# A decoder layer on one core: the prologue in another order, half of softplus inside units 0 and 1

## The diff under test

- The loads of x and of the first K, Q and V weights move from ScalarE's queue to SyncE's, behind ctx; the channel constants go to ScalarE's. TensorE runs five products of zeros, two ahead of the input projection and three behind it; ScalarE runs one Silu on zeros first.
- The high part of x is made for batch row 0 by ScalarE, and for the others by GpSimd; V's high part is made by VectorE.
- VectorE now reads z: max(z + b, 0), then z - 2 max(z + b, 0), whose exponential with bias b is exp(-|z + b|). The correction is subtracted from max(z + b, 0) ahead of the logarithm, so behind it stand one addition (delta) and one product (du).
- Of the second half, z is read in the prologue; exp, ln(1 + e) and its sums go into unit 0, and delta, du and the start of y into unit 1. ScalarE makes both starts of y.
- GpSimd raises q's mean squares, scales q, and then raises k's. The last V fill of unit 0 and both early fills of batch row 1 move later; one of these fills, and the copies of all three, go into unit 0.

```diff
@@ -223,12 +226,15 @@
             for half in range(2):
                 at = slice(half * 512, (half + 1) * 512)
                 sp.dma_start(ctx_s[:, at], ctxT[:, at]).then_inc(s_ctx[half], 16)
-                if half == 0:
-                    sp.dma_start(chan[:, :, :], channels.rearrange("(c p) n -> p c n", p=P)).then_inc(s_chan, 16)
+            for k in range(KD):
+                sp.dma_start(xT_raw[k], xT[k * P:(k + 1) * P, :]).then_inc(s_x, 16)
+            for x_ in (K, Q):
+                sp.dma_start(wq_raw[:, x_], wkqv[0, x_].rearrange("(k p) n -> p k n", p=P)).then_inc(s_wraw[x_], 16)
             sp.wait_ge(s_zeroed, 1)
             for low in (0, LOW):
                 sp.dma_start(xp_w[:, :, low:low + DR + 2 * DS], x_projT.rearrange("(c p) n -> p c n", p=P)).then_inc(s_small, 16)
             sp.dma_start(dt_w[0:DR, :], dt_projT).then_inc(s_small, 16)
...
+            pe.wait_ge(s_zeros, 1)
+            for _ in range(2):
+                pe.matmul(bank[7][:, :], zeros[:, :], bcast(zeros[:, 0:1], [P, 512]), start=True, stop=True)
             pe.wait_ge(s_inw, 16)
             for half in range(2):
                 pe.wait_ge(s_ctx[half], 16)
                 for c in range(NC):
                     pe.matmul(bank[2 + 2 * half + c][:, :], in_w[:, c * P:(c + 1) * P],
                               ctx_s[:, half * 512:(half + 1) * 512], start=True, stop=True).then_inc(s_inproj, 1)
+            for _ in range(3):
+                pe.matmul(bank[7][:, :], zeros[:, :], bcast(zeros[:, 0:1], [P, 512]), start=True, stop=True)
...
-                pe.wait_ge(s_xds, half + 1)
+                pe.wait_ge((s_xds, s_xds1)[half], 1)
                 for c in range(NC):
                     pe.matmul(bank[2 + 2 * half + c][:, :], dt_w[:, c * P:(c + 1) * P],
...
-            fill(0, 0, 0, 0)
-            x_dbl(0)
-            x_dbl(1)
-            fill(0, 0, 1, 0)
-            dt(0)
-            fill(0, 0, 2)
-            dt(1)
-            fill(0, 0, 3)
-            fill(0, 0, 4, 0)
-            fill(0, 0, 5)
             def turns(n, src, banks=turn):
...
                 scores(U, 0)
                 spread(U, i, u, 0)
                 scores(U, 1)
+                if U == 0:
+                    fill(1, 1, 1)
                 ahead(2)
                 scores(U, 2)
...
-            pe.wait_ge(s_z, 1)
+            x_dbl(0)
+            pe.wait_ge(s_xsplit, KD)
+            fill(0, 0, 0, 0)
+            fill(0, 0, 1, 0)
+            dt(0)
+            fill(0, 0, 2)
+            fill(0, 0, 3)
+            x_dbl(1)
             pe.wait_ge(s_const, 1)
+            pe.wait_ge(s_zabs, 2)
             turn_k(0, 0, 0)
             turn_k(0, 1, 1)
-            fill(1, 1, 0)
+            dt(1)
+            fill(0, 0, 4, 0)
             for t in range(NT):
                 pe.wait_ge(s_evac, t + 1)
                 turn_q(0, t, t)
-            fill(1, 1, 1)
-            pe.wait_ge(s_xdhl, 1)
+            fill(0, 0, 5)
+            pe.wait_ge(s_xsplit, 2 * KD)
+            fill(1, 1, 0)
+            pe.wait_ge(s_zabs, 4)
+            pe.wait_ge(s_xdhl, 2)
             for U in range(GROUPS * B - 1):
                 unit(U // B, U % B, U < GROUPS * B - 2)
...
-            for k in range(KD):
-                act.dma_start(xT_raw[k], xT[k * P:(k + 1) * P, :]).then_inc(s_x, 16)
-            for x_ in range(3):
-                act.dma_start(wq_raw[:, x_], wkqv[0, x_].rearrange("(k p) n -> p k n", p=P)).then_inc(s_wraw[x_], 16)
-            def high_x(half):
+            act.dma_start(chan[:, :, :], channels.rearrange("(c p) n -> p c n", p=P)).then_inc(s_chan, 16)
+            act.wait_ge(s_zeros, 1)
+            act.activation(pool_mark[:, :], zeros[:, 0:1], ACT.Silu)
+            def high_x():
                 for k in range(KD):
-                    act.activation(xhl[:, HI, k, half * 512:(half + 1) * 512], xT_raw[k][:, half * 512:(half + 1) * 512],
-                                   ACT.Copy).then_inc(s_xhi, 1)
+                    act.activation(xhl[:, HI, k, 0:T], xT_raw[k][:, 0:T], ACT.Copy).then_inc(s_xhi, 1)
             def high_w(part):
                 act.wait_ge(s_wraw[part], 16)
...
-            def read_z(half):
+            def copy_xdbl():
+                act.wait_ge(s_xdbl, 1)
+                act.activation(xd_s[:, 0:512], bank[6][:, :], ACT.Copy).then_inc(s_xds, 1)
+            def start_y(half):
+                at = slice(half * 512, (half + 1) * 512)
+                act.wait_ge(s_rest, half + 1)
+                for c in range(NC):
+                    last = act.activation(y_m[:, c, at], u_s[:, c, at], ACT.Copy, scale=dsk_s[:, c:c + 1])
+                last.then_inc(s_ystart, 1)
+            def exp_z(half):
                 at = slice(half * 512, (half + 1) * 512)
                 for c in range(NC):
-                    z = bank[2 + 2 * half + c][:, :]
-                    act.wait_ge(s_dt, 2 * half + c + 1)
-                    act.activation(du[:, c, at], z, ACT.Abs, bias=db_s[:, c:c + 1])
-                    last = act.activation(y_m[:, c, at], z, ACT.Relu, bias=db_s[:, c:c + 1])
-                last.then_inc(s_z, 1)
-            def exp_z(half):
-                at = slice(half * 512, (half + 1) * 512)
-                act.wait_ge(s_z, half + 1)
-                act.activation(delta[:, :, at], du[:, :, at], ACT.Exp, scale=-1.0).then_inc(s_e, 1)
+                    act.wait_ge(s_zabs, 2 * half + c + 1)
+                    last = act.activation(delta[:, c, at], du[:, c, at], ACT.Exp, bias=db_s[:, c:c + 1])
+                last.then_inc(s_e, 1)
             def ln_z(half):
                 at = slice(half * 512, (half + 1) * 512)
...
+            first_tap(1, 1)
             high_w(K)
-            for c in range(NC):
-                first_tap(1, c)
+            silu_u(0)
             high_w(Q)
-            silu_u(0)
-            high_x(1)
-            high_w(V)
+            copy_xdbl()
+            silu_u(1)
             copy_proj(0, 0, 0)
-            silu_u(1)
-            copy_xdbl(0)
-            copy_xdbl(1)
             copy_proj(0, 0, 1)
-            read_z(0)
             copy_proj(0, 0, 2)
+            copy_proj(0, 0, 3)
             exp_z(0)
             act.activation(a_s[:, :, :], al_s[:, :, :], ACT.Exp).then_inc(s_ready, 1)
-            copy_proj(0, 0, 3)
-            read_z(1)
-            copy_proj(0, 0, 4)
-            exp_z(1)
-            copy_proj(0, 0, 5)
-            ln_z(0)
-            ln_z(1)
             def turned(n, count, banks=turn):
                 act.wait_ge(s_turned, count + 1)
...
                 softcap(U, u, 0)
+                if U == 0:
+                    act.wait_ge(s_delta, 1)
+                    act.wait_ge(s_cur, 1)
+                    decay(U, u, 0)
                 exps(U, 0)
+                if U == 0:
+                    copy_proj(0, 0, 5)
                 softcap(U, u, 1)
+                if U == 0:
+                    copy_proj(1, 1, 0)
                 exps(U, 1)
+                if U == 0:
+                    start_y(0)
+                    copy_proj(1, 1, 1)
                 ahead(2)
                 softcap(U, u, 2)
                 exps(U, 2)
                 ahead(3)
+                if U == 0:
+                    exp_z(1)
                 decay(U, u, 1)
                 softcap(U, u, 3)
                 exps(U, 3)
@@ -842,6 +855,8 @@
                 decay(U, u, 2)
                 ahead(5)
                 decay(U, u, 3)
+                if U == 1:
+                    start_y(1)
                 for t in range(NT):
                     copy_turned(oT[:, HI], t, n0 + O_TURN + t, count + (O_TURN + t))
                 ahead(0)
@@ -853,6 +868,8 @@
                     gate(1)
                 if u == B - 1:
                     act.wait_ge(s_cur, i + 2)
+                if U == 0:
+                    ln_z(1)
                 decay(U + 1, (u + 1) % B, 0)
                 if i == LAST and u == 1:
                     gate(0)
...
                 copy_k(t, t, t)
-            copy_proj(1, 1, 0)
-            act.wait_ge(s_xsplit, 2 * KD)
+            copy_proj(0, 0, 4)
+            ln_z(0)
             for t in range(NT):
                 copy_turned(qT, t, t, NT + t)
-            copy_proj(1, 1, 1)
-            act.wait_ge(s_delta, 1)
-            act.wait_ge(s_cur, 1)
-            decay(0, 0, 0)
+            act.wait_ge(s_stat, 1)
             for U in range(GROUPS * B - 1):
                 unit(U // B, U % B, U < GROUPS * B - 2)
...
+            def read_z(half):
+                at = slice(half * 512, (half + 1) * 512)
+                for c in range(NC):
+                    dve.wait_ge(s_dt, 2 * half + c + 1)
+                    dve.tensor_scalar(y_m[:, c, at], bank[2 + 2 * half + c][:, :], db_s[:, c:c + 1], 0.0,
+                                      ALU.add, ALU.max).then_inc(s_z, 1)
+                for c in range(NC):
+                    dve.wait_ge(s_z, 2 * half + c + 1)
```

(212 more changed lines are left out.)

3 lines of the change are left out of this document (removed).

## The program it belongs to

```python
def attention(x):                      # B=4, T=256, D=256, 16 heads of 128
    q, k, v = heads(x @ wq.T), heads(x @ wk.T), heads(x @ wv.T)
    q, k = rope(rmsnorm(q, q_norm_w)), rope(rmsnorm(k, k_norm_w))
    s = 50 * tanh(q @ k.T * 128 ** -0.5 / 50)
    return (softmax(causal(s)) @ v) @ wo.T

def ssm(ctx, z):                       # 256 channels, 16 states
    u = silu(conv4(in_proj_w @ ctx) + conv_b)
    dt_lo, Bm, Cm = split(x_proj_w @ u)
    delta = softplus(dt_proj_w @ dt_lo + dt_proj_b)
    state[t] = state[t - 1] * exp(delta[t] * A) + delta[t] * u[t] * Bm[t]
    return (state @ Cm + D * u) * silu(z)

def moe(x):                            # 8 experts, top 2
    return sum(w[e] * ((silu(x @ wi_0[e]) * (x @ wi_1[e])) @ wo[e]) for e in range(8))

x = layernorm(x + attention(x))
x = layernorm(x + ssm(ctx, x))
x = layernorm(x + moe(x))
```

## Baseline

| | |
|---|---|
| median of three runs | 537.44 us (537.36 to 538.94) |
| the profiled execution | 535.96 us, span 534.2 us |
| TensorE (PE) busy | 495.0 us, 93% |
| VectorE (DVE) busy | 422.3 us, 79% |
| ScalarE (ACT) busy | 365.2 us, 68% |
| GpSimd (POOL) busy | 356.0 us, 67% |
| chain that ended last | PE 62%, DVE 16%, POOL 9%, ACT 8%, issue 4% |

### Its profile

How to read it: one execution, slowest core, us unless ns; L and a number is a source line. 1 busy time by engine, 2 the same in 40 slices (tenths; PEclk the granted TensorE clock), 3 DMA queues, 4 the chain that set the end, 5 groups by cost and what they waited for, 6 DMA issues and landing times.

```text
span 534.2 us, 9322 instructions
## 1 busy us (share of the span) xinstructions
PE 495.0 (93%) x3352; PEld 445.4 (83%) x3352; DVE 422.3 (79%) x759; ACT 365.2 (68%) x814; POOL 356.0 (67%) x284
## 2 busy tenths in 40 slices
PE   4776999999999999999999999977989999999993
PEld 1355888888888988988988888767989989999993
DVE  1949889898898998987989998978887654554567
ACT  3898678888888888888889788998624223433221
POOL 2844799976899977799989898777937522430002
PEclk9897899999999999999999999999999999999998
DMA  9600011110011110010020200200100011200002
GB/s 286 205 1 1 0 40 42 39 40 2 0 41 40 39 41 1 1 40 1 2 89 30 60 1 1 60 1 1 61 1 2 3 57 33 87 1 1 1 1 79
DMA packets 16269, 19.21 MB, mean 36 GB/s; under 512 B 2264, under 2 KB 12640, under 8 KB 16224
## 3 DMA queue, kind: packets, MB, share of 16 engines
q1 hardware_dynamic: 15120, 16.00, 9.8%
q10 hardware_dynamic: 1104, 2.62, 1.3%
HBM read 17.57 MB, written 1.05 MB: 35 GB/s over the span
## 4 chain that ended last, share of the span: by engine, by line
PE 62%; DVE 16%; POOL 9%; ACT 8%; issue 4%; DMA 1%; POOLq 0%; SPq 0%; DVEq 0%; ACTq 0%
PE bank L268 15%; PE bank L270 14%; PE bank L269 14%; PE bank L326 4%; PE bank L342 4%; DVE hb L1072 3%; POOL rs L1481 3%; PE bank L353 2%; PE bank L365 2%; POOL wo_hl L1514 2%; POOL y_m L1503 2%; PE bank L343 2%; PE bank L354 2%; PE bank L355 2%; DVE ss L989 2%
## 5 line engine op out<-in xcount | busy, mean ns | idle before, releaser
L1503 POOL TENSOR_TENSOR y_m<-y_m,hb 128x512 f32<-128x512 f32 x64 | 103.1, 1611 | 27.2 <-DVE hb L1077 26.1
L1072 DVE TENSOR_TENSOR_SCAN hb<-dA,hb 128x512 f32<-128x512 f32 x63 | 92.7, 1471 | 2.0
L1494 POOL TENSOR_TENSOR pT<-pT,causal 128x256 f32<-128x256 f32 x64 | 57.6, 905 | 10.9 <-ACT pT L755 10.8
L767 ACT ACTIVATE dA<-delta,a_cur 128x255 f32<-128x255 f32 x126 | 58.5, 531 | 4.4 <-DVE a_cur L1052 4.4
L268 PE MATMUL bank<-wkq,xhl 128*128 128x512 f32 x128 | 56.4, 441 | 4.6 <-POOL wkq L1508 4.3
L1481 POOL TENSOR_TENSOR rs<-ss,mhalf 128x16 f32<-128x16 f32 x16 | 46.6, 2912 | 13.1 <-DVE ss L989 12.6
L270 PE MATMUL bank<-wkq,xhl 128*128 128x512 f32 x128 | 51.6, 403 | 0.0
L269 PE MATMUL bank<-wkq,xhl 128*128 128x512 f32 x128 | 51.1, 399 | 0.0
L813 ACT ACTIVATE wv<-qk 128x512 fp32r<-128x512 f32 x31 | 19.6, 632 | 44.7 <-DVE qk L1216 35.8
L1216 DVE TENSOR_TENSOR qk<-squares,bank 128x512 f32<-128x512 f32 x31 | 21.3, 686 | 35.3 <-ACT squares L807 28.9
L989 DVE TENSOR_REDUCE ss<-squares 128x4 f32<-128x516 f32 x64 | 43.4, 679 | 6.8 <-ACT squares L645 6.6
(11 more groups left out here) (221 smaller groups left out, 1731.5 us busy)
## 6 DMA issues: line engine op xcount, KB each, us to landing
wraw<-in_experts SPq DMA_DIRECT2D x8, 768.0 KB, 4.8
wraw<-in_wkqv SPq DMA_DIRECT2D x9, 512.0 KB, 3.4
wo_raw<-in_woT SPq DMA_DIRECT2D x4, 512.0 KB, 5.0
wraw<-in_wkqv ACTq DMA_DIRECT2D x3, 512.0 KB, 8.7
y_acc<-in_x SPq DMA_DIRECT2D x1, 1024.0 KB, 8.6
out<-xn SPq DMA_DIRECT2D x3, 256.0 KB, 2.1
o_s<-in_xT ACTq DMA_DIRECT2D x1, 512.0 KB, 4.3
qT<-in_xT ACTq DMA_DIRECT2D x1, 512.0 KB, 5.9
```

The costliest lines, as they stand in the source:

```text
L767: last = act.activation(dst[:, c, 1:T], delta[:, c, u * T + 1:(u + 1) * T], ACT.Exp, scale=a_cur[:, c, j:j + 1])
L1072: dve.tensor_tensor_scan(h, a.rearrange("p c t -> p (c t)"), h, 0.0, ALU.mult, ALU.add).then_inc(s_scan, 1)
L1494: pool.tensor_tensor(d, d, bcast(causal[:, :].rearrange("p (o t) -> p o t", o=1), [P, 2, P]), ALU.mult).then_inc(s_masked, 1)
L1503: pool.tensor_tensor(y, y, hb[:, j % 2], ALU.add).then_inc(s_ysum, 1)
```

## Measured

Faster: a run takes 0.5% less time than it did.

The kernel after takes 535.53 us (median of 13 runs, 533.26 to 537.06), the kernel before in the same rounds 537.46 us (13 runs). The ratio is 0.995, with a 95% interval of 0.9935 to 0.9965: faster by 1.9 us by the medians, and by 0.5% or 2.7 us by the ratio. The profiled execution took 534.53 us.

What follows compares the result with a forecast made beforehand. The prediction took TensorE to set the pace behind the prologue. A first tanh some 12 us earlier, less 3 us for work moved into units 0 and 1, left about 9.4 us: 528.0 us, range 522.5 to 533.0.

Steps and rivals of the forecast that it cites:

- TensorE sets the pace behind the prologue: Behind the prologue: TensorE is busy for all 10 us at full clock between 60 and 70 us, so it bounds the kernel.
- the first tanh comes some 12 us earlier: End of the prologue: ScalarE's first tanh, at 50.10 us before, was expected some 12 us earlier through the new order.
- the idle time and the low clock: TensorE between 30 and 60 us: 7.4 us idle plus 3.9 us of busy time stretched by low clock, about 11 us.
- 3 us go to the moved work in units 0 and 1: Units 0 and 1: the second half's exponential, logarithm and sums, and three fill copies in unit 0, cost 3 us.
- the stretch of 30 to 60 us would lose its holes: TensorE between 30 and 60 us: holes with 7.4 us of idle time come from order; what counts is how much closes.
- The slower way that the prediction named: Unit 0: moved ScalarE and VectorE work stalls it by the prologue's saving plus 3 us, 540.5 us; slower had chance 0.05.

## Looking back

### Why the prediction was wrong

The prediction was 528.0 us (522.5 to 533.0); the kernel after takes 535.53 us against 537.46 before. The direction was right, the size was not: 9.4 us were forecast and 1.9 us came (2.7 us by the ratio).

**That TensorE sets the pace behind the prologue: right.** The kernel with the second half's softplus work left out of units 0 and 1 (the first two of the 16 attention units) shows it: it starts unit 0, with ScalarE's first tanh, 12.6 us earlier than the kernel before and is still 12.4 us ahead at the ends of units 0 to 3, and it takes 524.59 us. What is won in front of unit 0 is kept when the second half's work doesn't stand in the units.

**That the first tanh comes some 12 us earlier: right.** It moved from 50.10 to 37.94 us, 12.16 us. The new order of ScalarE (one logarithm and not two behind the copies of k), q's power ahead of k's on GpSimd (1.91 us and not 2.92 us ahead of q's scaling) and only one addition and one product behind the logarithm stand ahead of it in the traces, but no run takes these and the other changes of the prologue apart, so what each of them brought isn't shown. The prediction didn't work the 12 us out either: the idle time and the low clock that it added up come to about 11 us, and its sum of 9.4 + 3 starts from 12.4.

**That 3 us go to the moved work in units 0 and 1: wrong, and this is the step that failed.** In the profiled executions 10.85 us went: units 0 to 3 took 5.69, 1.82, 2.77 and 0.57 us longer than before. The prediction gave the 3 us without working them out. The main cause is the second half's softplus work inside units 0 and 1: with all of it left out the kernel took 524.59 us, 10.9 us less than the kernel after by the medians (9 us by the ratios to before, 0.9782 against 0.995), and units 0 to 3 took 23.93, 20.92, 20.33 and 19.90 us, where before they took 23.76, 20.90, 20.32 and 19.88. At like granted clocks the difference stands: 523.66 to 525.21 us at means of 0.989 to 0.992, against 533.26 to 536.15 us at 0.988 to 0.991.

The prediction counted the moved work by the engine time that it takes, some 2 us on ScalarE and several on VectorE, and left GpSimd's product out of this count. Two things were not read:

- What stands behind the work in its engine's list. VectorE has the second half's sums from 51.27 to 55.10 us, and behind them a scan step and then the normalized output that TensorE needs to get its bank back: TensorE waited 2.98 us. With VectorE's share alone left out (the sum 1 + e, the correction and the sum that makes delta) that wait was gone and the kernel took 530.18 us, 5.3 us less than the kernel after by the medians and 4.3 us by the ratios. It is the largest of the three shares.
- How full the engine was. In the profile of before, GpSimd's timeline shows no gap from 80.73 to 96.79 us, from the end of unit 1 into unit 2, where the product now stands. A product of 2.40 us had no hole to go to: it shifted weight splits, sums of y and at last the masks of unit 2, for which TensorE waited 2.10 us. With this product alone left out the kernel took 532.09 us, 3.4 us less by the medians and 2.0 us by the ratios, and unit 2 took 20.83 us in place of 23.09.

The share that the prediction counted first, ScalarE's exponential and logarithm with their table loads (and the start of y), gave nothing back that can be measured when it alone was left out: the kernel took 534.21 us, a ratio to before of 0.9952 (0.9936 to 0.9969) where the kernel after has 0.995. TensorE still waited for VectorE and GpSimd in that kernel, so whether ScalarE's share would cost something without these waits isn't shown.

**That the stretch of 30 to 60 us would lose its holes: only half right.** Between 30 and 60 us TensorE still idles for 2.76 + 0.41 + 2.98 = 6.2 us, where it did for 7.4 us, and the granted clock is 0.68 between 40 and 50 us, where it was 0.66; only between 50 and 60 us has it risen, from 0.83 to 1.00. The holes are now those of unit 0 and no longer those of the prologue. The slower way that the prediction named, the moved work stalling unit 0 by all that the prologue saves, was nearer to what happened: 10.85 of 12.16 us went. But they went over four units, ScalarE's work had no measurable part in it, and GpSimd's had one.

What stays open is the part of unit 0's loss that isn't VectorE's. With VectorE's share left out unit 0 still took 26.43 us, 2.7 us more than before, with the granted clock at 0.50 (1.2 GHz) for some 6 us after TensorE had waited 2.30 us for ScalarE's copy of a fill. The wait alone needn't cost that: with all of the second half's work left out it was there too (2.31 us), the clock stayed at 1.00 and unit 0 took 23.93 us. With this copy and another put ahead of unit 0 the wait was gone and the clock stayed at 1.00 in the profiled execution, and unit 0 took 25.83 us; but the median, 533.89 us with a ratio of 0.9964 (0.9936 to 0.9993), can't be told from that of the kernel after.

### What to carry to other kernels

Work that is taken out of a prologue isn't priced by its own duration where it lands: look at what stands behind it in that engine's list, and whether the engine that sets the pace waits for that. Look first at whether the receiving engine has a gap in just that stretch; on GpSimd, with no gap from 80.73 to 96.79 us, 2.40 us of new work came back as 2.3 us of a unit, while ScalarE's share, left out alone, gave nothing back. Follow the lead from unit to unit (first tanh, end of each unit): the place where it shrinks names the cause sooner than busy times, which hardly moved here.

### What was not expected of the hardware

After the same wait of 2.31 us of TensorE for a copy in unit 0 the granted clock fell in one kernel's profiled execution and not in another's. The busy time by stretch (start:end, length, then TensorE, its weight loads, VectorE, ScalarE and GpSimd, granted clock, DMA share, GB/s), the kernel after:

```profile
40.00:42.00 2.00, 1.59 (x4) 1.30 (x5) 1.97 (x2) 2.00 (x6) 0.68 (x1) 0.50 0.00 0
42.00:44.00 2.00, 2.00 (x7) 1.52 (x6) 0.93 (x2) 2.00 (x5) 0.98 (x2) 0.50 0.00 0
44.00:46.00 2.00, 2.00 (x6) 1.61 (x5) 1.49 (x2) 0.63 (x3) 1.04 (x1) 0.50 0.00 0
```

and the kernel with the second half's softplus work left out of units 0 and 1:

```profile
40.00:42.00 2.00, 2.00 (x8) 1.41 (x9) 2.00 (x3) 2.00 (x6) 0.23 (x2) 1.00 0.00 0
42.00:44.00 2.00, 2.00 (x13) 1.74 (x12) 0.83 (x2) 2.00 (x5) 1.44 (x2) 1.00 0.00 0
44.00:46.00 2.00, 2.00 (x14) 1.74 (x13) 2.00 (x5) 1.97 (x6) 0.57 (x1) 1.00 0.00 0
```

These three stretches hold 17 products at half the clock (0.50, which is 1.2 GHz) in the one and 35 at full clock (1.00, which is 2.4 GHz) in the other. The Trainium skill, "TensorE: Matmul & The Clock Gate", section "What's actually happening", says that one and the same kernel can have a different number of slow products from run to run; the traces agree in so far as one wait has both outcomes here, in two kernels.

GpSimd's scaling of two tiles of q took 3.94 us in unit 0 of the kernel after, beside VectorE's sum and scan, which read two operands from SBUF, and 2.04 us where VectorE's sums were left out and neither stood beside it. The Trainium skill, "SBUF — State Buffer", section "Who interferes with whom", says that a VectorE instruction with two inputs in SBUF contends with a GpSimd instruction that reads SBUF; these two rows agree with it. So VectorE's moved work, with the scan that it pushed back, held GpSimd up by 1.9 us as well; TensorE's timeline shows no wait for that in unit 0.
